# First attention layer: seven of the twelve weight products of a block computed as three float32r products each instead of one fp32 product

### Which function is being tuned?

```python
for i in range(4):
    residual = x
    q = x @ Wq[i] + bq[i];  k = x @ Wk[i] + bk[i];  v = x @ Wv[i] + bv[i]
    Q = elu(q) + 1.0;  K = elu(k) + 1.0
    KV = einsum('nsh,nsh->nh', K, v);  Ksum = sum(K, axis=1)
    V = Q * KV[:, None, :] / (Q * Ksum[:, None, :] + 1e-06)
    a = gelu(gelu(V @ Wo[i] + bo[i]))
    x = ln(a + residual, ln1_s[i], ln1_b[i])
    residual = x
    h = gelu(x @ W1[i] + b1[i])          # 128 -> 512
    f = gelu(h @ W2[i] + b2[i])          # 512 -> 128
    x = ln(f + residual, ln2_s[i], ln2_b[i])
```

### Which lines change?

The inputs of queries, keys, values and of the first feed-forward product are split in two tiles: `y_high`, y rounded to float32r, and `y_rest`, the exact remainder. The weights of these four products are split in the same way, once, at the start of the stage. Each of the seven products (queries, keys, values, four of the first feed-forward product) is then `matmul_parts`: three float32r products into one PSUM tile. ScalarE writes `y_high` ahead of `y`, VectorE subtracts. Two pairs of tiles now share memory (`eq` with `ga`, `junk` with `sq`). The output projection, the second feed-forward product and the norm's products stay plain fp32.

```diff
+        y_high = [st.sbuf(f"y_high{s}", [P, C]) for s in streams]
+        y_rest = [st.sbuf(f"y_rest{s}", [P, C]) for s in streams]
+        SPLIT = NB * (3 * P + FF)
+        w_high, w_rest = st.sbuf("w_high", [P, SPLIT]), st.sbuf("w_rest", [P, SPLIT])
-        eq = [st.sbuf(f"eq{s}", [P, C]) for s in streams]
-        junk = [st.sbuf(f"junk{s}", [P, C]) for s in streams]
+        eq, junk = ga, sq
...
                 def qk(trip, group, i):
                     for s in group:
-                        pe.wait_ge(y_ready, normed(trip, s, 2 * i))
+                        pe.wait_ge(y_split, split(trip, s, 2 * i))
                         for j, name in enumerate(("wq", "wk")):
-                            nc.tensor.matmul(bank[s][j][:, :], wt(name, i), y[s][:, :],
-                                             start=True, stop=True).then_inc(qk_ready, 1)
+                            matmul_parts(nc, bank[s][j][:, :], wt_parts(name, i), (y_high[s][:, :], y_rest[s][:, :]),
+                                         True, True).then_inc(qk_ready, 1)
...
@@ scalar, norm
-                        nc.scalar.activation(y[s][:, :], cen[s][:, :], ACT.Identity,
-                                             bias=wt(bias, i) if n else 0.0).then_inc(y_ready, 1)
+                        shift = wt(bias, i) if n else 0.0
+                        if n < 2 * NB:
+                            nc.scalar.activation(y_high[s][:, :].bitcast(FP32R), cen[s][:, :], ACT.Identity, bias=shift)
+                        nc.scalar.activation(y[s][:, :], cen[s][:, :], ACT.Identity, bias=shift).then_inc(y_ready, 1)
@@ scalar, before the loop
+                def round_weights():
+                    act.wait_ge(loaded, 16)
+                    for name, o in split_at.items():
+                        at, n = cut[name][0], NB * cut[name][1]
+                        op = nc.scalar.activation(w_high[:, o:o + n].bitcast(FP32R), w[:, at:at + n], ACT.Copy)
+                    op.then_inc(w_rounded, 1)
@@ vector
+                def part(trip, which):
+                    for s, n in which:
+                        if n < 2 * NB:
+                            dve.wait_ge(y_ready, normed(trip, s, n))
+                            nc.vector.tensor_tensor(y_rest[s][:, :].bitcast(FP32R), y[s][:, :], y_high[s][:, :],
+                                                    ALU.subtract).then_inc(y_split, 1)
...
+                dve.wait_ge(w_rounded, 1)
+                for name, o in split_at.items():
+                    at, n = cut[name][0], NB * cut[name][1]
+                    op = nc.vector.tensor_tensor(w_rest[:, o:o + n].bitcast(FP32R), w[:, at:at + n],
+                                                 w_high[:, o:o + n], ALU.subtract)
+                op.then_inc(w_split, 1)
                 with dve.Fori(0, NCH // ST) as trip:
...
                         if what == "norm":
                             norm(trip, *of)
+                            part(trip, *of)
```

More of the change, by code:

```diff
@@ L243, in l0_attention @@
                                           for s in what[2][0])}
+    split_order = {sn: m for m, sn in enumerate(sn for sn in norm_at if sn[1] < 2 * NB)}
     NORMS, SUMS, BLOCKS = len(norm_at), len(norm_at) - ST, len(att_at)
@@ L260, in wt, with wt_parts @@
             return w[:, o:o + (width if n is None else n)]
+        split_at = {}
+        for name, width in (("wq", P), ("wk", P), ("wv", P), ("w1", FF)):
+            split_at[name] = sum(NB * cut[n][1] for n in split_at)
+        def wt_parts(name, i, a=0):
+            o = split_at[name] + i * cut[name][1] + a
+            return w_high[:, o:o + P], w_rest[:, o:o + P]
         streams = range(ST)
         y = [st.sbuf(f"y{s}", [P, C]) for s in streams]
+        y_high = [st.sbuf(f"y_high{s}", [P, C]) for s in streams]
+        y_rest = [st.sbuf(f"y_rest{s}", [P, C]) for s in streams]
+        SPLIT = NB * (3 * P + FF)
+        w_high, w_rest = st.sbuf("w_high", [P, SPLIT]), st.sbuf("w_rest", [P, SPLIT])
         cen = [st.sbuf(f"cen{s}", [P, C]) for s in streams]
@@ L283, in l0_attention @@
         y_ready = st.sem("y_ready")
+        y_split = st.sem("y_split")
+        w_rounded, w_split = st.sem("w_rounded"), st.sem("w_split")
         qk_ready = st.sem("qk_ready")
@@ L306, in normed, with split @@
                 return trip * NORMS + norm_at[s, n] + 1
+            def split(trip, s, n):
+                return trip * len(split_order) + split_order[s, n] + 1
             def summed(trip, s, n):
@@ L343, in values @@
                         pe.wait_ge(exp_ready, attended(trip, s, i) * 2 - 1)
-                        nc.tensor.matmul(bank[s][0][:, :], wt("wv", i), y[s][:, :],
-                                         start=True, stop=True).then_inc(vproj_ready, 1)
+                        matmul_parts(nc, bank[s][0][:, :], wt_parts("wv", i), (y_high[s][:, :], y_rest[s][:, :]),
+                                     True, True).then_inc(vproj_ready, 1)
                 def project(trip, group, i):
@@ L355, in inner @@
                         if half == 0:
-                            pe.wait_ge(y_ready, normed(trip, s, 2 * i + 1))
+                            pe.wait_ge(y_split, split(trip, s, 2 * i + 1))
                         for j in (2 * half, 2 * half + 1):
@@ L359, in inner @@
                                 pe.wait_ge(hg_ready, inner_done(trip, s, i, j - 2))
-                            nc.tensor.matmul(bank[s][j % 2][:, :], wt("w1", i, j * P, P), y[s][:, :],
-                                             start=True, stop=True).then_inc(h_ready, 1)
+                            matmul_parts(nc, bank[s][j % 2][:, :], wt_parts("w1", i, j * P),
+                                         (y_high[s][:, :], y_rest[s][:, :]), True, True).then_inc(h_ready, 1)
                 def outer(trip, group, i):
@@ L376, in _ @@
                             pe.wait_ge(loaded, 16)
+                            pe.wait_ge(w_split, 1)
                         if what == "norm":
@@ L431, in feed_gelus @@
                                              bias=wt("b2", i)).then_inc(a_ready, 1)
+                def round_weights():
[4 more added lines that the diff above has]
+                    op.then_inc(w_rounded, 1)
+                round_weights()
                 with act.Fori(0, NCH // ST) as trip:
                     for m, (what, *of) in enumerate(plan):
-                        if m == 1:
-                            act.wait_ge(loaded, 16)
                         if what == "norm":
@@ L496, in _ @@
                     for m, (what, *of) in enumerate(plan):
-                        if m == 1:
-                            dve.wait_ge(loaded, 16)
                         if what == "norm":
                             norm(trip, *of)
+                            part(trip, *of)
                         elif of[0]:
```

### What did one profiled run look like?

How to read it: one execution, slowest core, us unless ns; L and a number is a source line. 1 busy time by engine, 2 the same in 40 slices (tenths; PEclk the granted TensorE clock), 3 DMA queues, 4 the chain that set the end, 5 groups by cost and what they waited for, 6 DMA issues and landing times. The chain is left out here.

```text
span 6204.0 us, 69725 instructions
## 1 busy us (share of the span) xinstructions
PE 5210.1 (84%) x22604; PEld 2979.1 (48%) x22652; DVE 3734.1 (60%) x7639; ACT 2449.3 (39%) x4187; POOL 1013.6 (16%) x1443
## 2 busy tenths in 40 slices
PE   7989898987888888669896987956678999997998
PEld 4544454454444444536554544532345555553554
DVE  5656565654545545431598888978954444555766
ACT  4656565622444444224352543512233443432221
POOL 2222222212121221201121221200011000000000
PEclk8989898978999999679797987967788999998999
DMA  1000000000000000000100001010000000000000
GB/s 48 1 1 1 1 1 1 1 1 4 0 0 0 0 0 0 31 2 0 32 15 24 19 13 30 15 37 25 16 10 10 0 0 0 0 0 12 0 0 27
DMA packets 88119, 58.53 MB, mean 9 GB/s; under 512 B 77936, under 2 KB 78320, under 8 KB 87024
## 3 DMA queue, kind: packets, MB, share of 16 engines
q1 hardware_dynamic: 87920, 56.15, 3.0%
HBM read 34.61 MB, written 21.50 MB: 9 GB/s over the span
## 5 line engine op out<-in xcount | busy, mean ns | idle before, releaser
L1775 PE MATMUL l1e_ps<-l1e_hg,l1f_w 128*128 128x512 f32 x1152 | 517.1, 592 | 0.0
L1704 ACT ACTIVATE l1e_hg<-l1e_ps,l1f_w 128x512 f32<-128x512 f32 x576 | 378.1, 689 | 39.5 <-PE l1e_ps L213 31.7
L1693 POOL TENSOR_TENSOR x<-x,l1e_wy 128x512 f32<-128x512 f32 x144 | 219.9, 1527 | 1006.8 <-DVE l1e_wy L1738 932.1
L1775 PEld LDWEIGHTS l1e_ps<-l1e_hg,l1f_w 128*128 128x128 f32 x1152 | 218.5, 190 | 220.8 <-issue 208.7
L211 PE MATMUL l1e_ps<-l1e_n_high,l1f_w_high 128*128 128x512 f32 x576 | 252.7, 439 | 76.1 <-DVE l1e_n_rest L1722 51.6
L517 POOL TENSOR_TENSOR l0a_ga<-l0a_ga,l0a_y 128x512 f32<-128x512 f32 x128 | 169.2, 1322 | 797.8 <-ACT l0a_ga L430 659.2
L2570 PE MATMUL l3a_ps<-l3a_qe,l3a_key 128*128 128x512 f32 x512 | 264.9, 599 | 16.5 <-ACT l3a_negT L2394 16.5
L979 DVE TENSOR_REDUCE l1a_mx<-l1a_ps 128x2 f32<-128x512 f32 (+1 forms) x384 | 232.3, 678 | 73.6 <-PE l1a_ps L1083 73.6
L360 PE MATMUL l0a_ps<-l0a_y,l0a_w 128*128 128x512 f32 x512 | 240.4, 615 | 17.4 <-ACT l0a_h L426 14.2
L2397 ACT ACTIVATE l3a_probs<-l3a_ps 128x512 f32<-128x512 f32 x256 | 152.8, 597 | 208.1 <-PE l3a_ps L2573 208.1
L1738 DVE SCALAR_TENSOR_TENSOR l1e_wy<-l1e_ps,l1f_w,l1e_gs 128x512 f32<-128x512 f32 x128 | 95.6, 747 | 230.2 <-PE l1e_ps L1775 222.1
(11 more groups left out here) (524 smaller groups left out, 11824.0 us busy)
## 6 DMA issues: line engine op xcount, KB each, us to landing
x<-in_x SPq DMA_DIRECT2D x1, 4096.0 KB, 12.1
l2a_v_scratch<-l2p_v SPq DMA_DIRECT2D x16, 256.0 KB, 2.3
l2a_q_scratch<-l2p_q SPq DMA_DIRECT2D x16, 256.0 KB, 2.5
l2a_k_scratch<-l2p_k SPq DMA_DIRECT2D x16, 256.0 KB, 3.2
l2o_o<-l2a_o_scratch SPq DMA_DIRECT2D x16, 256.0 KB, 3.2
out_xt<-x SPq DMA_DIRECT2D x1, 4096.0 KB, 11.1
l0a_w<-in_l_attention SPq DMA_DIRECT2D x1, 3098.0 KB, 10.0
l2r_k<-l2a_k_scratch SPq DMA_DIRECT2D x96, 32.0 KB, 1.8
```

The lines of the kernel that those rows point to most:

```text
L1693: nc.gpsimd.tensor_tensor(xs, xs, wy[:, n % 2, :], ALU.add).then_inc(summed, 1)
L1704: nc.scalar.activation(hg[:, n % 2, j, :], bank[j][:, :], ACT.Gelu_apprx_tanh, bias=b1[:, e, j:j + 1]).then_inc(hg_ready, 1)
L1775: mm = nc.tensor.matmul(bank[4 + n % 2][:, :], w2[:, e, j, :], hg[:, n % 2, j, :], start=j == 0, stop=j == FT - 1)
```

### How long did it take before?

| | |
|---|---|
| time, median of 3 | 6196.86 us (6196.7 to 6209.19) |
| profiled execution, its own time | 6205.73 us |
| its span | 6204.0 us |
| granted TensorE clock, mean of the span | 0.887 |
| first attention stage (23 to 1272 us of the span): TensorE busy | 1103.01 us |
| the same: VectorE busy | 740.20 us |
| the same: ScalarE busy | 711.14 us |
| the same: GpSimd busy | 331.07 us |
| the same: granted TensorE clock | 0.89 |
| one y tile by ScalarE (L401), mean | 722 ns |
| one difference of two 128x512 tiles by VectorE (L159), mean | 687 ns |
| first use of the weights by TensorE (L338) | at 30.5 us |

### What did the forecast say?

VectorE's chain, fed by ScalarE, was taken to bound the phases. Full phases 36 us, short phases 12 and start 14 made 62 us slower; a possible 15 us for TensorE's clock came on top. Forecast 6274 us, range 6225 to 6335.

### Did it help?

The kernel now needs 0.74% more time.

The changed kernel takes 6249.55 us (median of 4 runs, 6239.32 to 6254.47); the kernel before took 6201.66 us beside it (6196.7 to 6209.19). The ratio is 1.0074, with a 95% interval of 1.0055 to 1.0093: slower by 48 us. The time lies in the range of the prediction (6225 to 6335 us, 6274 us as the likeliest) and on its side.

The account below looks back on a forecast made before the run.

Parts of the forecast that it names:

- TensorE is not what sets the phases: First attention stage: TensorE, busy 88%, ends nearly every phase waiting for VectorE's attended values, 89.3 us in all.
- the 70 us: 448 products, each 0.16 us shorter as float32r triples; most of this TensorE time only lengthens its wait for VectorE.
- TensorE as the limit: Opposite case: TensorE sets the phases, 70 us come off less 14 us at the start, about 6140 us; faster: chance 0.10.
- ScalarE's extra pass delays the exponentials: Between norm and exponentials, four more ScalarE tiles at 0.72 us start the exponentials 2.9 us later per phase.
- the 12 us for the short phases: Short phases at the starts of the four trips add 12 us.
- The wait for the value product is given back: VectorE's 1.58 us wait per phase vanishes as values arrive in time, leaving net 1.3 us in some 28 phases, 36 us.
- The subtractions: VectorE's four subtractions of 0.69 us per phase fit into the delay of the exponentials, adding nothing.
- The start: Once, norm 0 waits for the weights' load, rounding and remainders, about 8 us serial work plus the load: 14 us.
- TensorE's clock: Longer TensorE gaps may slow some norms or outer products afterwards, another 0.5 us a phase, 15 us.

Follow-up runs that it names:

- the products alone: Changed kernel without ScalarE's extra pass, subtraction or wait for it; weights still prepared before norm 0, float32r products kept, remainder a constant tile: 6202.31 us.
- the pass alone: Kernel before plus weights prepared ahead of norm 0 and ScalarE's unused extra writing of y_high; plain fp32 products, no subtraction: 6277.47 us.
- the start alone: Kernel before with weights loaded, rounded and subtracted ahead of norm 0; plain fp32 products, y not split: 6221.02 us.

### Why was the prediction right, and where its sizes were off?

**The main cause.** The change is 48 us slower because splitting y costs more than the faster products bring. In the order in which the parts were added on the chip: the serial start of the stage, the rounding and subtraction of the weights ahead of norm 0, costs 16.7 us (6221.02 against 6204.32 us); the float32r products then bring 18.7 us (6202.31 us); ScalarE's extra pass over y costs 50 us on top of them (6250.57 us, 48.0 us over its own run of before, where the products alone were 2.0 us under theirs); VectorE's subtraction adds 3.3 us and TensorE's wait for it 1.2 us, which can't be told from nothing. That makes 52.5 us, the excess of the changed kernel when it was timed again, against 48 us at first. The subtraction is not cheap by itself, though: with it and without the pass the kernel took 6258.10 us, 56.8 us over the kernel before. With the float32r products the two are not summed. With plain products they are: there the pass alone made 6277.47 us, and with the subtraction and its wait 6305.27 us.

**TensorE is not what sets the phases: right, but the time taken off went elsewhere.** The prediction said that a TensorE busy for 88% still ends each phase waiting for VectorE's attended values, and that most of the 70 us taken from it would only lengthen that wait. The float32r products and the start together, without any cost of splitting y, took 6202.31 us, the time of before; TensorE as the limit would have given about 6150 us. But the wait for the attended values did not grow in that kernel, it fell from 88.6 to 51.7 us. TensorE waited for ScalarE's gelus in its place (55.5 us, 15.6 us with the start alone), and at a lower granted clock it was busy for only 8 to 10 us less a trip, where 18 us were taken off.

**ScalarE's extra pass delays the exponentials: right in mechanism, too large.** The prediction counted four tiles at 0.72 us, 2.9 us a phase. The trace shows 2.0 us (from first tile to table load 5.02 us, 2.98 us before). The tiles last 0.71 us each but start 0.61 us apart when nothing holds ScalarE up, and before the change they had been paced by VectorE's scales, so each pair took less than twice the old pace. The Trainium skill, page "ScalarE: Activation LUTs", section "What ACT_TABLE_LOAD costs", states that back-to-back activations overlap by about 93 ns; this trace agrees, with 0.10 us. The step that was mis-sized is this term: 2.9 us in 28 phases is 81 us, and with the 12 us for the short phases at the starts of the trips 93 us. The pass measured 56.5 us on plain products and 50 us on float32r products.

**The wait for the value product is given back: it went, but it was not time won.** The prediction took 1.58 us a phase off the cost, 44 us in 28 phases, since the faster products would have the values ready in time. VectorE's wait fell from 38.2 to 6.3 us in the stage. But it fell from 37.5 to 7.7 us as well when ScalarE's pass alone was added to plain products, and that kernel was slower by the pass's whole 56.5 us: TensorE's wait for ScalarE's gelus rose there from 15.6 to 47.9 us. And the faster products alone, which took the same wait from 37.5 to 4.5 us, brought 18.7 us.

**The subtractions: VectorE's own time fits in, as predicted, but TensorE's wait for them was left out.** The prediction counted only VectorE's four times 0.69 us. With the subtractions and without the pass, VectorE still waited 35.5 us for the exponentials behind them. What came late was TensorE's first product, 3.97 us after VectorE's first scale instead of 1.92 us, and the kernel took 6258.10 us against 6202.31 us without either. In the changed kernel leaving the subtraction and its wait out gave 6250.57 us, so this omission cost the prediction little, and that was luck.

**The start: right.** 14 us were predicted, 16.7 us measured, 15.7 us seen in the trace.

**TensorE's clock: counted as an extra 15 us, not separated by a run.** The granted clock of the three later trips is 0.87 to 0.88, and 0.89 before. With the products alone it is 0.85 to 0.86, and there it takes from the gain: in a piece of 3.8 us after a wait of 2.19 us the granted clock was 0.55, and four triples took 4.45 us instead of 2.8 us. That happened in 15 of 28 such places, some 22 us of TensorE time by an estimate from these rows (15 times 1.5 us); how much of it lies on the path no run shows. At 0.50, which is the lower of its two levels, 1.2 of 2.4 GHz, three float32r products (1.28 us) take longer than one plain fp32 product at the full level (0.86 us). The Trainium skill, page "TensorE: Matmul & The Clock Gate", section "Wait — 56ns, not 53.3ns?", gives 426.7 ns from start to start for 512 columns on a cold array; the trace has 0.43 us where the granted clock was 0.50 (605.93 to 606.36 us).

**The sum.** The terms added up to 77 us, 29 us above the measured 48 us. The pass was 37 to 43 us too large, and the value wait was counted as 44 us given back where the products brought 19 us. These two errors stand against each other, so that the time came as near as it did is in part luck. The 15 us for the clock are real in some part that stays open. What joins the errors is TensorE's wait on ScalarE's gelus, 54.1 us in the stage against 14.2 us before: the prediction followed the exponentials into VectorE's attention, and set nothing down for the gelus, which the same pass holds up and which keep the products from being worth more.

### What carries over to other kernels?

Ask of a faster instruction which wait it stands in front of. Here 70 us of TensorE work were bought with a pass of ScalarE that sits alone between the norm and everything else, and without the split of y the faster products brought 19 us. Two added delays in one stretch need not sum: take each out alone, and both together, before one is called the cause. Taking out either the pass or the subtraction changed nothing here beyond the uncertainty, and taking out both, with the wait for the subtraction, brought 54.5 us. A wait that disappears is not yet time won: see which wait has grown in its place. Work that is done once, as a rounding of weights, may belong behind the first work that does not need it; ahead of norm 0 it cost 16.7 us, and the other order was not tried.

### What did the runs show that was not expected?

- A product that is faster can be slower in its place. The four products behind the wait for the first gelu took 3.53 us as plain fp32 and, in the phase shown, 4.45 us as float32r triples, at a granted clock of 0.55 after 2.19 us of waiting. The wait's length alone doesn't decide it: with the products alone 15 of 18 waits of 2.2 us were followed by such slow triples, in the changed kernel 2 of 21, where the other 19 groups took 2.9 us. What decides it stays open.
- The same change of products was worth 18.7 us alone and 48.5 us beside the split of y (6305.27 us with the split and plain products, 101.0 us over the kernel before, against 52.5 us for the whole change). What it is worth depends on what else delays the phase.
- With ScalarE's pass alone on plain products, three phases late in a trip took 37.6 us each at a granted clock of 0.86, where without the pass they took 32.7 to 34.6 us at 0.95, a difference of 3 us or more for a pass of 2.0 us. So part of the 56.5 us that the pass cost there seems to be clock and not ScalarE's time; no run here separates the two.
